# Reordering the projections between the levels of a gated linear attention, and joining its two program blocks into one

## The chip, the core and the metric

The kernel runs on one core of a Trainium2 chip. The metric is the device time of one execution in microseconds (us). The engines are TensorE (PE; PEld is its weight load), VectorE (DVE), ScalarE (ACT), GpSimd (POOL) and SyncE (SP). Each works through its own list of instructions in order and waits on semaphores that the others raise.

## The reference

x has 8 sequences of 1024 tokens with 128 features. Two sublayers are added to it, each between two layer norms:

```python
def attention(x):                      # 8 heads of 64
    xn = layernorm(x) * gamma + beta
    q, k, v = heads(xn @ Wq), heads(xn @ Wk), heads(xn @ Wv)
    alpha = sigmoid(heads(xn @ Wa + ba))
    k = k / max(norm(k), 1e-12)
    for t in tokens:                   # S is 64x64 per head
        S = alpha[t][:, None] * S + k[t][:, None] * v[t][None, :]
        o[t] = S.T @ q[t]
    return concat(o) @ Wo + x

def mixture(x):                        # 8 experts, 2 chosen, 176 wide, and a shared one, 352 wide
    c = top2_of_softmax(x @ gate_w.T)  # weights normalized, times 2.5
    y = sum(c[e] * ((silu(x @ w_gate[e]) * (x @ w_up[e])) @ w_down[e]) for e in range(8))
    return y + (silu(x @ sw_gate) * (x @ sw_up)) @ sw_down

x = x + layernorm(attention(layernorm(x)))
x = x + layernorm(mixture(layernorm(x)))
```

## The kernel before

The 8192 tokens are 16 groups (NG) of 512 (GT), two groups to a sequence. The kernel has two halves, each a program block of its own (`with nc.Block()`): first the attention of all groups, then the mixture of all groups. A block ends on all engines before the next begins.

**Attention.** The recurrence is computed by levels. A group has 4 head pairs in two halves c = 0, 1 of two pairs i = 0, 1 each; a half has 7 levels l = 0 to 6 for runs of 1, 2, 4, ... 64 tokens. At a level TensorE multiplies keys with queries for both pairs (`level`, lines 741 to 763: L750 is level 0, L753 level 1, L757 levels 2 to 4, L760 levels 5 and 6) in tiles of 64 by 64 of the array. VectorE then multiplies queries and keys of a pair with the products of gates over a run (`update`, L1042), which the next level of that pair reads, and merges the scores of a level below 5 into the block AC (`merge`, L1056 and L1067). ScalarE spreads AC into the score tile AT (`spread`, L892) and places levels 5 and 6 in it (`place`, L883). The first level of the next half reuses the accumulator bank of level 5, and so waits for the placement of level 5. GpSimd multiplies queries with gates (`one_run`, L967), multiplies gates over runs (`gate_products`, L980), and does the roots of the norms (`roots`, L464 to L468, and `key_norms`, L986).

Between the levels TensorE does the other items of the work, in an order written by hand, `BESIDE[c, l]`: those that come behind level l of half c, as (kind, offset of the group, number). The kinds are

- k, q, a, v: projections of 128 columns, each three matmuls (`split3`, L327 to L329) on the whole array of 128 by 128, fp32 split into a high and a low part;
- s: the squares of keys summed by head (L716), l: the router's logits (L711), w: scores times values (L779), kv: keys times values (L723), all in tiles of 128 by 64;
- f: queries times states (L794), 64 by 64;
- o: the output projection (L335); r, x, t: transposes (L731, L704), 128 by 128.

`LEADING` stands ahead of the first group, `TAILING` behind the last. All items but w, f and o write in turn to two accumulator banks PJ. `bank_free(i)` waits, before item i, until item i - 2 has been read: by VectorE for v, s and kv, by ScalarE for the others. ScalarE goes through the same lists (`take`), in the same order: k, q and a are copied out there (L841 with the squares L843, L851, L857), and between them stand the spreads, the placements, and the normalizations `apply` (L473): XHAT, the coming group, behind the items of (0, 2), when GpSimd's roots are there; XH2, the tokens fed to the router (`fed_tiles`), behind those of (0, 3); OSUM, the attention's output, behind those of (1, 3). The spread of half 1 stands ahead of the a in (1, 5), the placement of level 5 ahead of the items of level 6, that of level 6 of half 1 behind them.

```python
if i < 2:
    return
kind, g, n = items[i - 2]
...
else:
    pe.wait_ge(s.act_evac, nth_taken[items[i - 2]])
```

**Mixture.** Each group has 14 units of 128 hidden columns (3 of them the shared expert's), 96 in the last: `hidden` makes G and U (three matmuls each), ScalarE the Silu, VectorE the products, ScalarE and GpSimd the rounded and the low part, and `down` adds the unit to Y three units later. The first thing on TensorE is the transposes of the routing weights; beside the first units stand the output projection and the router of the last group.

Of the kernel before, what the change touches and what calls it, by code (L numbers as in the profile page):

```python
# [27 lines left out]
P = 128  # L28
# [34 lines left out]
class AttentionSems:  # L63


    def __init__(self, sem):
# [40 lines left out]
        self.wdh_ready = sem("wdh_ready")  # L107
        self.all = [self.link, self.plink, self.in_stat, self.in_root, self.out_stat, self.out_root, self.x2_stat,
# [4 lines left out]
                    self.exp_done, self.sel_ready, self.guh_ready, self.k_squared, self.wdh_ready]  # L113
# [145 lines left out]
def build(nc, x, Wq, Wk, Wv, Wa, ba, Wo, gamma, beta, gate_w, w_gate, w_up, w_down, sw_gate, sw_up, sw_down,  # L259
# [4 lines left out]
    with top:  # L264
# [56 lines left out]
        def norms(s):  # L321
            return Norms(nc, s, ST, MV, VE, RS, HALF)

# [92 lines left out]
        att = ExitStack()  # L416
        with att:
# [95 lines left out]
            def of_fours(p, h, at, cols, first):  # L513
# [25 lines left out]
            TAILING = [("r", NG - 1, 2), ("r", NG - 1, 3), ("w", NG - 1, 2), ("x", NG - 2, 0), ("w", NG - 1, 3), ("kv", NG - 1, 1),  # L539
# [120 lines left out]
            with nc.Block() as block:  # L660
                @block.sync
                def _(sp):
                    opening_loads(sp)

                @block.tensor
                def _(pe):
                    def bank_free(i):

                        if i < 2:
                            return  # L670
                        kind, g, n = items[i - 2]
                        if kind == "v":
                            pe.wait_ge(s.v_scaled, g * NT + n + 1)
                        elif kind == "s":
                            pe.wait_ge(s.n_read, g * NP_ + n + 1)
                        elif kind == "kv":
                            pe.wait_ge(s.s_step, s_all(g, n))
                        else:
                            pe.wait_ge(s.act_evac, nth_taken[items[i - 2]])

                    def project(it):

                        kind, g, n = it
                        i = at_item[it]
                        bank = PJ[i % 2]
                        bank_free(i)
                        if kind in "kqa":
                            if n < 2 and g:
                                pe.wait_ge(s.xl_ready, g)
                            w, cols = "qkva".index(kind), slice(n * P, (n + 1) * P)  # L690
                            last = split3(bank[:, :], WH[:, w, cols], WL[:, w, cols], XH[:, g % 2, :], XL[:, g % 2, :])
                        elif kind == "v":
                            toks = slice(n * P, (n + 1) * P)
                            if g == 0 and n == 0:
                                pe.wait_ge(first.w_low, 4)
                            last = split3(bank[:, :], XH[:, g % 2, toks], XL[:, g % 2, toks], WH[:, 2, :], WL[:, 2, :])
                        elif kind in "xt":
                            if kind == "x":
                                pe.wait_ge(s.xh2_ready, g + 1)
                            else:  # L700
                                pe.wait_ge(s.xhat_ready, g)
                            src = XH2 if kind == "x" else XHAT
                            for t in range(NT):
                                last = nc.tensor.transpose(bank[:, t * P:(t + 1) * P], src[:, t, :], ident[:, :])  # L704
                        elif kind == "l":
                            pe.wait_ge(s.act_evac, nth_taken["x", g, 0])
                            if g == 0:
                                pe.wait_ge(load_c, (1 + 2 * NP_) * 16)
                            for t in range(NT):
                                for b in range(0, P, CB):  # L710
                                    last = nc.tensor.matmul(bank[b:b + CB, t * E:(t + 1) * E], XT2[:, t * P + b:t * P + b + CB], GW[:, :], start=True, stop=True)  # L711
                        elif kind == "s":
                            pe.wait_ge(s.k_squared, g * NP_ + n + 1)
                            for t in range(NT):
                                for b in range(0, P, CB):
                                    last = nc.tensor.matmul(bank[b:b + CB, t * 2:t * 2 + 2], KSQ[:, n % 2, t * P + b:t * P + b + CB], SELH[:, :], start=True, stop=True)  # L716
                        elif kind == "kv":
                            pe.wait_ge(s.act_evac, nth_taken["r", g, 2 * n + 1])
                            for j in range(2):
                                for t in range(kv_tiles(g)):  # L720
                                    for h in range(2):
                                        head = (2 * n + j) * 2 + h
                                        last = nc.tensor.matmul(bank[h * DH:(h + 1) * DH, (j * NT + t) * DH:(j * NT + t + 1) * DH],  # L723
                                                                KTOK[:, j, t, h * DH:(h + 1) * DH], V[:, t, head * DH:(head + 1) * DH],
                                                                start=True, stop=True)
                            last.then_inc(s.kv_done, 1)
                            return
                        else:
                            pe.wait_ge(s.up, up(g, n // 2, NL - 1, n % 2))
                            for t in range(NT):  # L730
                                last = nc.tensor.transpose(bank[:, t * P:(t + 1) * P], Z[:, n, K, t * P:(t + 1) * P], ident[:, :])  # L731
                        last.then_inc(s.proj_done, 1)

                    def level(g, c, l, i):
                        p, sz, bank = 2 * c + i, LEVELS[l], bank_of(g, c, l)
                        if l == 0:
                            pe.wait_ge(s.act_evac, max(nth_taken["k", g, p], nth_taken["q", g, p]))
                        else:
                            pe.wait_ge(s.up, up(g, c, l - 1, i))
                        if l >= 2:  # L740
                            pe.wait_ge(s.merged, mg(g, c, l - 2))
                        elif half(g, c):
                            pe.wait_ge(s.placed, pl(g, c - 1, l + BLOCKS))
                        for t in range(NT):
                            for b in range(0, P, CB if l < BLOCKS else 2 * sz):
                                for h in range(2):
                                    cols, n = slice(t * P + b, t * P + b + CB), (i * NT + t) * HC
                                    if l == 0:
                                        out = bank[b:b + CB, h, n:n + HC]
                                        last = nc.tensor.matmul(out, keys(p, h, cols), of_fours(p, h, 0, cols, True), start=True, stop=True)  # L750
                                    elif l == 1:
                                        out = bank[b:b + CB, h, :].rearrange("p (x n) -> p x n", x=2)[:, :, n:n + HC]
                                        last = nc.tensor.matmul(out, keys(p, h, cols), of_fours(p, h, 2, cols, False), start=True, stop=True)  # L753
                                    elif l < BLOCKS:
                                        out = bank[b:b + CB, h, n:n + HC]
                                        seconds = queries(p, h, cols).rearrange("p (m two s) -> p m two s", two=2, s=sz)[:, :, 1, :]
                                        last = nc.tensor.matmul(out, keys(p, h, cols), seconds, start=True, stop=True)  # L757
                                    else:
# [5 lines left out]
                    def within_tiles(g, p):  # L764

                        c, i = p // 2, p % 2
                        if i == 0:
# [3 lines left out]
                            if half(g, c):  # L771
                                pe.wait_ge(s.ot_ready, half(g, c))
# [42 lines left out]
                    for it in LEADING:  # L815
                        project(it)
# [777 lines left out]
```

## Time and profile before

| | before |
|---|---|
| median of 3 runs | 1300.12 us (1299.5 to 1301.6) |
| profiled execution | 1305.49 us |
| its span, first to last instruction | 1303.7 us |
| mean granted TensorE clock | 0.986 |
| share of the span busy: PE, PEld, DVE, ACT, POOL | 96%, 77%, 76%, 64%, 67% |
| instructions | 50178 |

The profile is of one execution. Busy times are shares of the span; a matmul's end is modelled and reaches into the next one's start, so that the distance from one start to the next tells more than a duration. Times in the rows are from the span's start. A bracket at the end of a row is the idle time of the engine before it, and what ended it. Attention runs up to about 778, the mixture from 779 on.

### The profile page before, as it was taken

Reading aid. Unit: us, or ns where it says so; the run is one execution under the profiler, and the core shown is the slowest. Engines: PE = TensorE matmul, PEld = TensorE weight load, DVE = VectorE, ACT = ScalarE, POOL = GpSimd, SP = SyncE. Lnnn points to the kernel's source line nnn. Section 1 sums busy time; section 2 is a strip of 40 time slices with the busy share of each in tenths; the row PEclk is TensorE's granted clock in tenths of the full one; section 3 lists DMA queues with packets and bytes.
Section 4 is the critical chain, followed back from the end, with each engine's and each line's share of the span. In section 5 each row is a group of like instructions: output and inputs, shape, how many; then the busy total and the mean of one; then the engine's idle time right before and its main releaser. Section 6 shows DMA issues by size and latency. Waiting matters only on the chain. (4 is left out here: it accounts for less than half of the span.)

```text
span 1303.7 us, 50178 instructions
## 1 busy us (share of the span) xinstructions
PE 1253.9 (96%) x21288; PEld 999.1 (77%) x21288; DVE 987.9 (76%) x2139; ACT 829.0 (64%) x1533; POOL 873.1 (67%) x948
## 2 busy tenths in 40 slices
PE   5999999999999999999999979999999999999998
PEld 3777787787777788778877867777777777777776
DVE  4789798887888988988888867687666666666665
ACT  5466767667766665766766644666666666666664
POOL 5466577568558657756855875677777776777775
PEclk9899999999999999999999969999999999999999
DMA  8000000000000000000000000000000000000000
GB/s 233 31 4 4 4 4 4 3 4 4 4 4 4 4 4 4 4 3 4 4 3 4 3 3 1 1 9 9 9 9 17 9 9 9 9 9 9 10 9 17
DMA packets 18126, 15.86 MB, mean 12 GB/s; under 512 B 2816, under 2 KB 15472, under 8 KB 17904
## 3 DMA queue, kind: packets, MB, share of 16 engines
q1 hardware_dynamic: 17904, 12.65, 3.4%
q8 instruction: 170, 2.79, 0.9%
q14 instruction: 52, 0.43, 0.1%
HBM read 8.45 MB, written 4.19 MB: 10 GB/s over the span
## 5 line engine op out<-in xcount | busy, mean ns | idle before, releaser
L1441 POOL TENSOR_TENSOR HGL<-HG,HGH 128x512 fp32r<-128x512 f32 x222 | 288.1, 1302 | 148.7 <-ACT HGH L1374 147.2
L1042 DVE TENSOR_TENSOR Z<-Z,TT 128x512 f32<-128x512 f32 x384 | 263.8, 727 | 34.6 <-PE L L760 24.5
L1478 DVE TENSOR_TENSOR TU<-SG,U 128x512 f32<-128x512 f32 x176 | 120.1, 682 | 128.0 <-PE U L329 69.2
L1418 ACT ACTIVATE SG<-G 128x512 f32<-128x512 f32 x224 | 133.3, 595 | 112.1 <-PE G L329 111.9
L1374 ACT ACTIVATE HGH<-HG 128x512 fp32r<-128x512 f32 x224 | 140.6, 627 | 36.8 <-DVE HG L1482 32.5
L1482 DVE TENSOR_TENSOR HG<-TU,C 128x512 f32<-128x512 f32 x176 | 120.9, 687 | 6.1
L757 PEld LDWEIGHTS L<-Z 64*64 64x64 f32 x6144 | 103.0, 138 | 25.9 <-DVE Z L1042 19.4
L841 ACT ACTIVATE Z<-PJ 128x512 f32<-128x512 f32 x64 | 38.4, 601 | 128.1 <-PE PJ L329 128.1
L757 PE MATMUL L<-Z 64*64 64x32 f32 x6144 | 114.0, 223 | 5.0 <-DVE Z L1042 3.7
L967 POOL TENSOR_TENSOR Z<-Z,AL 128x512 f32<-128x512 f32 x64 | 87.4, 1376 | 43.4 <-ACT Z L851 24.1
L1067 DVE COPY_PREDICATED AC<-MASK,L 128x512 f32<-128x512 uint32 x128 | 109.7, 857 | 0.0
L465 POOL TENSOR_SCALAR VAR<-MVA 128x4 f32<-128x4 f32 x47 | 16.8, 357 | 134.7 <-DVE MVA L453 132.4
L986 POOL TENSOR_TENSOR RN<-N,HALF 128x16 f32<-128x16 f32 x32 | 96.9, 3029 | 10.2 <-DVE N L1073 10.2
L980 POOL TENSOR_TENSOR TT<-TT 128x256 f32<-128x256 f32 (+2 forms) x192 | 93.6, 487 | 15.1
L327 PE MATMUL PJ<-XH,WHL 128*128 128x512 f32 x192 | 95.7, 498 | 7.6 <-DVE XL L653 2.3
L1311 PE MATMUL Y<-HGH,WDL 128*128 128x512 f32 x224 | 91.0, 406 | 4.0 <-POOL HGL L1441 2.7
L327 PE MATMUL G<-XH,WHL 128*128 128x512 f32 x224 | 94.6, 422 | 0.0
L327 PE MATMUL U<-XH,WHL 128*128 128x512 f32 x224 | 89.3, 399 | 0.6 <-DVE TU L1478 0.5
L328 PE MATMUL U<-XL,GUH 128*128 128x512 f32 x224 | 89.0, 398 | 0.0
L328 PE MATMUL G<-XL,GUH 128*128 128x512 f32 x224 | 88.5, 395 | 0.0
L329 PE MATMUL G<-XH,GUH 128*128 128x512 f32 x224 | 88.2, 394 | 0.0
L1312 PE MATMUL Y<-HGL,WDH 128*128 128x512 f32 x224 | 88.2, 394 | 0.0
(204 smaller groups left out, 3134.2 us busy)
## 6 DMA issues: line engine op xcount, KB each, us to landing
out<-X SPq DMA_DIRECT2D x15, 256.0 KB, 2.3
GUR<-in_L_ffn_w_gate SPq DMA_DIRECT2D x1, 704.0 KB, 16.7
GUR<-in_L_ffn_w_up SPq DMA_DIRECT2D x1, 704.0 KB, 7.0
WD<-in_L_ffn_w_down SPq DMA_DIRECT2D x1, 704.0 KB, 4.6
X<-in_L_attn_x SPq DMA_DIRECT2D x2, 256.0 KB, 3.6
Z<-in_L_attn_Wk SPq DMA_DIRECT2D x1, 256.0 KB, 3.1
Z<-in_L_attn_Wa SPq DMA_DIRECT2D x1, 256.0 KB, 4.1
Z<-in_L_attn_Wq SPq DMA_DIRECT2D x1, 256.0 KB, 4.3
```

What stands on the lines that cost most here:

```text
L327: nc.tensor.matmul(out, wl, xh, start=True, stop=False)
L328: nc.tensor.matmul(out, wh, xl, start=False, stop=False)
L757: last = nc.tensor.matmul(out, keys(p, h, cols), seconds, start=True, stop=True)
L980: nc.gpsimd.tensor_tensor(TT[:, pair, T_AT[sz]:T_AT[sz] + GT // sz], src[:, :, :, 0], src[:, :, :, 1], ALU.mult).then_inc(s.t_ready, 1)
L986: nc.gpsimd.tensor_tensor(RN[:, c, :, :].rearrange("p t h -> p (t h)"), N2[:, c, :, :].rearrange("p t h -> p (t h)"), HALF[:, 0:NT * 4], A ...
L1042: nc.vector.tensor_tensor(z, z, run, ALU.mult).then_inc(s.up, 1)
L1067: nc.vector.copy_predicated(out, mask, got).then_inc(s.merged, 1)
L1374: nc.scalar.activation(HGH[0:rows, n % RING, :], HG[0:rows, n % RING, :], ACT.Copy).then_inc(s.hgh_done, 1)
L1418: nc.scalar.activation(SG[0:rows, n % 2, :], G[n % 2][0:rows, :], ACT.Silu).then_inc(s.silu_done, 1)
L1441: nc.gpsimd.tensor_tensor(HGL[0:rows, n % RING, :], HG[0:rows, n % RING, :], HGH[0:rows, n % RING, :].bitcast(F32), ALU.subtract).then_inc ...
L1478: nc.vector.tensor_tensor(TU[:, n % 2, :], SG[:, n % 2, :], U[n % 2][:, :], ALU.mult).then_inc(s.tu_done, 1)
L1482: nc.vector.tensor_tensor(HG[:, n % RING, :], TU[:, n % 2, :], C[g % 2][:, :], ALU.mult).then_inc(s.hg_done, 1)
```

## The change

It has two parts. The items between the levels are put in another order, so that items which use the array in the same tile shape stand next to each other more often. And the two halves become one program block: `attention()` and `mixture()` return one function for each engine, and the engine's list is the first followed by the second. Four waits stand where the blocks met (`gates_free`, `others_free`, `buffers_free`, `output_free`), two semaphores are added for them (`gul_half`, `gul_ready`), and the first two units' gate products, `gate(0)` and `gate(1)`, are made in the attention's tail, ahead of the last two placements' products (w 2 and w 3). In the tail x stands behind kv; ScalarE's `fed_tiles` of the last but one group stands behind the last transposes' copies; a Silu on one column stands beside the last group.

```diff
                       (0, 1): [("k", 0, 2), ("w", -1, 3), ("kv", -1, 1)],
-                      (0, 2): [("k", 0, 3), ("s", 0, 2), ("q", 0, 2)],
-                      (0, 3): [("q", 0, 3), ("s", 0, 3)],
+                      (0, 2): [("s", 0, 2), ("k", 0, 3)],
+                      (0, 3): [("q", 0, 2), ("q", 0, 3), ("s", 0, 3)],
...
-                      (1, 2): [("k", 1, 0), ("l", -2, 0), ("a", 1, 0)],
+                      (1, 2): [("l", -2, 0), ("k", 1, 0), ("a", 1, 0)],
...
-                      (1, 5): [("q", 1, 1), ("s", 1, 1), ("a", 1, 1)],
-                      (1, 6): [("a", 1, 2), ("a", 1, 3)]}
+                      (1, 5): [("q", 1, 1), ("s", 1, 1)],
+                      (1, 6): [("a", 1, 1), ("a", 1, 2), ("a", 1, 3)]}
...
-            TAILING = [("r", NG - 1, 2), ("r", NG - 1, 3), ("w", NG - 1, 2), ("x", NG - 2, 0), ("w", NG - 1, 3), ("kv", NG - 1, 1),
+            TAILING = [("r", NG - 1, 2), ("r", NG - 1, 3), ("w", NG - 1, 2), ("w", NG - 1, 3), ("kv", NG - 1, 1), ("x", NG - 2, 0),
                        ("l", NG - 2, 0), ("f", NG - 1, 1)]
...
                     for it in TAILING:
+                        if it[0] == "w" and it[2] == 2:
+                            meanwhile(pe)
                         beside(it)
...
-                            if (c, l) == (1, BLOCKS) and it[0] == "a":
+                            if (c, l) == (1, BLOCKS) and it[0] == "s":
                                 spread(g, c)
                             take(it)
...
+                        if (g, c, l) == (NG - 1, 1, 0):
+                            nc.scalar.activation(WARM[:, :], HALF[:, 0:1], ACT.Silu)
...
-                        elif (g, c, l) == (NG - 1, 1, BLOCKS):
-                            fed_tiles(NG - 2)
                     for it in TAILING:
+                        if it[0] == "w" and it[2] == 2:
+                            fed_tiles(NG - 2)
                         take(it)
...
+            def gates_free(pe):
+                pe.wait_ge(A.placed, pl(NG - 1, 1, BLOCKS))
+                pe.wait_ge(A.gul_half, 1)
+            def others_free(pe):
+                pe.wait_ge(A.gul_ready, 1)
+                pe.wait_ge(A.act_evac, nth_taken["l", NG - 2, 0])
+                pe.wait_ge(A.s_step, s_all(NG - 1, 1))
+            def buffers_free(act):
+                act.wait_ge(A.s_step, s_all(NG - 1, 1))
+            def output_free(pe):
+                pe.wait_ge(A.ot_ready, 2 * NG)
...
+            def first_gates(pe):
+                gates_free(pe)
+                gate(0)
+                gate(1)
...
+        with nc.Block() as block:
+            @block.tensor
+            def _(pe):
+                att_tensor(pe, first_gates)
+                mix_tensor(pe)
```

## Rows read from the trace of the kernel before

**Rows 1.** The page's part 1: busy us, share of the span, instructions, by engine.

```profile
PE 1253.9 (96%) x21288; PEld 999.1 (77%) x21288; DVE 987.9 (76%) x2139; ACT 829.0 (64%) x1533; POOL 873.1 (67%) x948
```

**Rows 2.** TensorE's waits from 22 to 746: us in total, times, longest.

```profile
PE L L750 <- ACT AT L883: 2.8, 15, 0.2
PE PJ L704 <- ACT XH L473: 2.2, 7, 0.4
```

**Rows 3.** ScalarE's timeline at the turn to group 4: start, duration, instruction, count, idle.

```profile
201.74 1.65 ACT L473 ACTIVATE OSUM<-OSUM,NBA,RSA 128x128 f32<-128x128 f32 x4 [0.64 <-POOL NBA L468]
...
204.31 2.11 ACT L892 ACTIVATE AT<-AC 64x1024 f32<-64x1024 f32 x2
206.45 0.69 ACT L857 ACTIVATE AL<-PJ,BA 128x512 f32<-128x512 f32 x1
207.04 1.17 ACT L883 ACTIVATE AT<-L 32x512 f32<-32x512 f32 x2
```

**Rows 4.** TensorE's timeline at that turn, and the first level of group 5.

```profile
206.46 0.50 PE L327 MATMUL PJ<-XH,WHL 128*128 128x512 f32 x1
...
207.26 0.43 PE L327 MATMUL PJ<-XH,WHL 128*128 128x512 f32 x1
...
208.35 1.14 PE L750 MATMUL L<-Z 64*64 64x32 f32 x64 [0.20 <-ACT AT L883]
...
255.15 1.14 PE L750 MATMUL L<-Z 64*64 64x32 f32 x64 [0.16 <-ACT AT L883]
```

**Rows 5.** VectorE's timeline, level 2's updates and the reading of s2.

```profile
217.90 1.32 DVE L1042 TENSOR_TENSOR Z<-Z,TT 128x512 f32<-128x512 f32 x2
...
219.74 0.15 DVE L1073 TENSOR_SCALAR N<-PJ 128x8 f32<-128x8 f32 x1
```

**Rows 6.** TensorE's timeline from level 2 to level 4 of group 4, first half.

```profile
215.25 1.14 PE L757 MATMUL L<-Z 64*64 64x32 f32 x64
216.31 0.50 PE L327 MATMUL PJ<-XH,WHL 128*128 128x512 f32 x1
...
217.98 0.50 PE L327 MATMUL PJ<-XH,WHL 128*128 128x512 f32 x1
...
218.87 1.14 PE L757 MATMUL L<-Z 64*64 64x32 f32 x64
219.95 0.50 PE L327 MATMUL PJ<-XH,WHL 128*128 128x512 f32 x1
...
220.84 0.63 PE L716 MATMUL PJ<-SELH,KSQ 128*64 128x2 f32 x16
221.41 1.14 PE L757 MATMUL L<-Z 64*64 64x32 f32 x64
```

**Rows 7.** Busy us in that stretch: PE, PEld, DVE, ACT, POOL; clock.

```profile
209.08:221.70 12.62, 12.50 (x348) 10.09 (x343) 12.59 (x29) 7.72 (x15) 11.60 (x15) 1.00 0.02 5
```

**Rows 8.** GpSimd's timeline: the query product that reads a1, and the coming group's roots.

```profile
207.22 1.41 POOL L967 TENSOR_TENSOR Z<-Z,AL 128x512 f32<-128x512 f32 x1 [0.89 <-ACT AL L857]
...
219.41 0.21 POOL L468 TENSOR_TENSOR NBA<-NBA,RSA 128x8 f32<-128x8 f32 x1
```

**Rows 9.** ScalarE's timeline: the copy of q2, and XHAT.

```profile
218.98 0.60 ACT L851 ACTIVATE Z<-PJ 128x512 f32<-128x512 f32 x1 [0.39 <-PE PJ L329]
219.65 1.65 ACT L473 ACTIVATE XHAT<-X,NBA,RSA 128x128 f32<-128x128 f32 x4
```

**Rows 10.** TensorE's timeline at the seam: w 2, and the mixture's first transposes.

```profile
769.75 1.97 PE L779 MATMUL OB<-AT,V 128*64 128x128 f32 x16 [1.38 <-issue]
...
779.22 0.88 PE L1199 MATMUL C<-ident,ROUTES 128*16 128x128 f32 x4 [1.46 <-PEq L660]
```

**Rows 11.** ScalarE's timeline at the seam: the copy of x's transposes.

```profile
772.81 0.60 ACT L868 ACTIVATE XT<-PJ 128x512 f32<-128x512 f32 x1 [2.19 <-PE PJ L704]
```

**Rows 12.** Stretches around the seam: busy PE, PEld, DVE, ACT, POOL; granted clock.

```profile
776.00:778.00 2.00, 1.76 (x46) 1.19 (x44) 1.24 (x6) 0.37 (x2) 0.00 (x0) 1.00 0.00 0
780.00:782.00 2.00, 2.00 (x6) 1.55 (x6) 0.00 (x0) 1.84 (x2) 0.00 (x0) 0.50 0.01 4
```

More of the change, by code:

```diff
@@ L413, in build, with attention @@
         FORMER, CLOSING = slice(0, BATCH), slice(BATCH, NG * NT)
-        att = ExitStack()
-        with att:
+        def attention():
+            att = ExitStack()
             WH, WL = WHL[:, 0:4, :], WHL[:, 4:8, :]
@@ L658, in opening_vector @@
                 v.wait_ge(first.cleared, 2)
[L660 to L677, printed above, removed]
-                        else:
[L679 to L706, printed above, removed]
@@ L732, in project @@
[L732 to L737, printed above, removed]
-                        else:
[L739 to L758, printed above, removed]
-                                        out = bank[b:b + sz, h, (i * NT + t) * sz:(i * NT + t + 1) * sz]
-                                        last = nc.tensor.matmul(out, keys(p, h, slice(t * P + b, t * P + b + sz)),
-                                                                queries(p, h, slice(t * P + b + sz, t * P + b + 2 * sz)), start=True, stop=True)
-                        last.then_inc(s.lv_done, 1)
@@ L1160, in build @@
-        moe = ExitStack()
-        with moe:
+                        output_tiles(s, OB[0], range(2 * n, 2 * n + 2))
+                    else:
+                        project(it)
+                opening_tensor(pe)
+                for it in LEADING:
+                    project(it)
+                for g, c, l in STEPS:
+                    for i in range(2):
+                        level(g, c, l, i)
+                    for it in plan[g, c, l]:
+                        beside(it)
+                for it in TAILING:
+                    if it[0] == "w" and it[2] == 2:
+                        meanwhile(pe)
+                    beside(it)
@@ L1348, in _ @@
-                    transpose_routing(C[0], ROUTES).then_inc(z.ct_done, 1)
-                    for n, (g, f) in enumerate(UNITS):
-                        hidden(n)
-                        if n >= LAG:
-                            down(n - LAG)
-                        if f == 4 and g:
-                            turn_output(pe, s, out_of(g - 1), g)
-                        if g < NG - 1:
-                            coming(g + 1, f)
-                        if g == 0:
-                            last_group(f)
@@ new lines, in on_tensor @@
+                others_free(pe)
+                transpose_routing(C[0], ROUTES).then_inc(z.ct_done, 1)
+                for n, (g, f) in enumerate(UNITS):
+                    hidden(n)
+                    if n >= LAG:
+                        down(n - LAG)
+                    if f == 4 and g:
+                        turn_output(pe, s, out_of(g - 1), g)
+                    if g < NG - 1:
+                        coming(g + 1, f)
+                    if g == 0:
+                        last_group(f)
@@ new lines, in mixture, with _ @@
+            return on_sync, on_tensor, on_scalar, on_gpsimd, on_vector, first_gates
+        att_sync, att_tensor, att_scalar, att_gpsimd, att_vector, freed = attention()
+        mix_sync, mix_tensor, mix_scalar, mix_gpsimd, mix_vector, first_gates = mixture(*freed)
+        with nc.Block() as block:
+            @block.sync
+            def _(sp):
+                att_sync(sp)
+                mix_sync(sp)
+            @block.tensor
+            def _(pe):
+                att_tensor(pe, first_gates)
+                mix_tensor(pe)
+            @block.scalar
+            def _(act):
+                att_scalar(act)
+                mix_scalar(act)
+            @block.gpsimd
+            def _(pool):
+                att_gpsimd(pool)
+                mix_gpsimd(pool)
+            @block.vector
+            def _(v):
+                att_vector(v)
+                mix_vector(v)
```

1293 lines of the change are left out of this document (677 added, 616 removed).

## The prediction

> **What bounds the kernel now.** I read the page first: TensorE is busy for 96% of the span [rows 1]. Then the waits of TensorE in the attention half: it hardly waits for anybody, and the longest sum, 2.8 us in 15 waits, is the wait of a group's first level for a placement [rows 2]. Read alone these two say that TensorE is the bound, and that whatever shortens its queue shortens the kernel. So I went on to the timelines of all engines over one group of tokens (items numbered as in the code, group 4, its first level at 208.35) and asked at each step how long its releaser had been done. Nothing has more than some tenths of a microsecond to spare, and at three places it is another engine that sets the pace.
>
> First, the turn from one group to the next. ScalarE comes out of its OSUM normalization late and is then busy without a gap: copies, the spread of 2.11, the copy of gate product ("a",1,1), the placement of level 5, two more gate copies [rows 3]. The group's first level starts only when that placement is done: 0.20 idle before 208.35 [rows 4].
>
> Second, levels 2 and 3 of the first half. TensorE starts level 3 at 218.87; VectorE's two updates of level 2, which level 3 reads, end at 219.22 (start 217.90, 1.32 for both), the first some 0.6 earlier [rows 5, 6]. The second pair's matmuls begin half a level in, at about 219.35. So VectorE is only some 0.1 to 0.2 ahead, and it is busy back to back from the group's first update at 209.08 on: 12.59 of 12.62 us [rows 7]. The three items k2, s2, q2 that TensorE does before level 3 cost nothing as long as they fit under this.
>
> Third, GpSimd. From the moment that ScalarE hands over ("a",1,1) (207.14) it works without a gap, and the roots of the coming tokens' norms leave it at 219.62 [rows 8]; ScalarE's XHAT starts at 219.65, right behind [rows 9].
>
> **The change, part by part.** *The turn between groups.* ("a",1,1) moves from behind level 5 to behind level 6, so all three gate items stand in a row. In ScalarE's queue the spread keeps its place (it was ahead of the a, it is now ahead of the s, which ScalarE doesn't take), but the placement of level 5 now stands ahead of the copy of a1. The start of ScalarE's run doesn't move, since it comes from VectorE's statistics through GpSimd. So: spread to 206.42, placement 1.17 less an overlap of 0.1 to 207.5, copy of a1 0.69 to 208.2 [rows 3]. The third gate item uses the accumulator bank of the first (banks alternate and are freed two items later), so it can't start before 208.25, where it started at 207.26 before. It takes 0.80, as the item of 206.46 does, and the group's first level follows at 209.05 instead of 208.35 [rows 4]. The placement, for which that level waited, is now early, and this gives nothing. Price: 0.7 at each of 15 turns, 10.5 us. Bounds: 0.4 if the chain ahead of ScalarE's run moves up by 0.3, 0.8 if the third item's first weight load shows after its wait; 6 to 12 us.
>
> *Levels 2 and 3.* s2 goes ahead of k2, and q2 goes behind level 3, beside q3. All times from here with the 0.7 of the turn, which shifts TensorE and VectorE alike. Level 2 starts at 215.95 and ends after 1.06; s2 0.57, k2 0.89: TensorE is ready for level 3 at 218.5 [rows 6]. VectorE's updates end at 219.3 and 219.9 [rows 5]. So TensorE stands for 0.8, runs level 3 from 219.35 to 220.55, and only then does q2, which was hidden before. q2's bank is that of s2, which VectorE reads at 219.74 to 219.89, now 220.6 [rows 5]: 0.1 more. Then q2 0.80, q3 0.80, s3 0.57. Level 4 would start at 222.8, where 221.41 + 0.7 = 222.1 is the old place.
>
> s3 has to wait as well. Its bank is that of q2, and ScalarE copied q2 at 218.98, ahead of XHAT; now q2's copy comes behind XHAT, which waits for GpSimd's roots [rows 9]. GpSimd got a1 1.05 later, so the roots come between 219.6, if it makes that up, and 220.7; I take 220.3, nearer the later, since the run has no gap to give. XHAT 1.65, copy of q2 0.6: 222.55, against 222.25 when TensorE is ready for s3. Level 4 then starts at 223.2, 1.1 behind its shifted place; some 0.4 to 0.5 of this comes back, since the transposes of item x, which waited up to 0.4 for ScalarE in 7 groups [rows 2], no longer do. I take 0.6 for a group and 15 groups (the first has no such tight chain): 9 us. Bounds: 0.25, where GpSimd is not late at all and x gives back most, and 1.1, where the roots come at 220.7 and nothing comes back; 4 to 16 us.
>
> *The other moves.* l ahead of k0 and a0 saves a wait for a bank and a switch, but the level behind it waits for VectorE's updates, which run back to back from the states on; I cost it at nothing. The cover is VectorE's chain down to OSUM's statistics; if that cover were gone it would save 0.4 a group. The Silu table load set beside the last group lies in idle time of ScalarE, which has no projections of a next group to copy there; without that cover it is one table load, once. Two semaphores come in, no DMA moves: SyncE's two lists only stand behind one another. x behind kv in the tail is counted below.
>
> *One block.* The wait ahead of the last placements' products (1.38) is filled with the first six gate matmuls, and the 1.46 between the halves goes, which is what the sequencers took to end one block and begin the next [rows 10]. x now stands directly ahead of l, so l waits for x's copy of 0.60 and the hand-overs around it, 0.8 [rows 11]. 1.38 + 1.46 - 0.8 = 2.0 at the same clock. The granted clock was 1.00 (2.4 GHz) in the stretch 776 to 778, as the first half ended, and 0.50 (1.2 GHz) from 780 to 782, after the gap [rows 12]. If it doesn't fall, those 2 us would take 1; I take 0.8 of it, and 2.5 for the upper bound, where the matmuls put in rise it sooner as well. Gain 2.8, bounds 1.5 and 4.5.
>
> Sum: 10.5 + 9 - 2.8 = 16.7 us. The profiled execution took 1305.49 for a span of 1303.7, so 1322.2 by its own time; the median of the runs shown is 1300.12, 5.4 lower, and gets 1316.8.
>
> **The rivals.** *TensorE is the bound as the page says, and the kernel gets faster.* By the rows, k2, s2, q2 take 2.56 (216.31 to 218.87) and q3, s3 1.46; after the change, without any wait, they would take 0.57 + 0.89 + 0.80 + 0.80 + 0.57 = 3.63: 0.39 less [rows 6]. Three such places in a group give 1.2, over 15.5 groups 18 us, and with the block 1279. For it: TensorE waits little. Against it: the releasers above. It decides if VectorE's update of level 2 ends more than 0.8 earlier than I have it, and ScalarE's copy of a1 is done a microsecond earlier. What a place in the row costs is seen in the rows: a projection between two items of another tile shape takes 0.89, next to one of its own shape 0.80 [rows 4, 6]. The Trainium skill (TensorEngine Tiling (Array Packing), Key Properties) says why: changing the tiling mode drains TensorE. By that rule alone this change is a gain in every group, and the time would be the 1279 of this rival; the rows agree that a switch costs something, but put other engines' ends in the place of it.
>
> *The moves cancel and only the block counts*: 1300.1 - 2.8 = 1297.3. It needs VectorE and ScalarE to move up with TensorE at both places.
>
> *Only the turn costs*, since q2 finds room: 1300.1 + 10.5 - 2.8 = 1307.8; this lies in my forecast's range.
>
> *All bounds bad*: GpSimd's lateness is passed on whole, 12 + 16 - 1.5: 1326.6, and more if a VectorE operation is stretched as well.
>
> **How the numbers follow.** My forecast, slower by the sum with its bounds (6 + 4 - 4.5 = 5.5 to 26.5: 1305.6 to 1326.6), gets 0.75; faster with TensorE as the bound 0.10; only the block 0.06; between them and my range (1298 to 1305) 0.04; beyond 1326.6 0.05. A range of 1300 to 1328 leaves out the first two and a part of the last two: under 2 in 10. 0.2%, 2.6 us, is about what a measurement of this kernel can tell from no change; the second rival lies at this bound and is shared out. Slower 0.81, same 0.06, faster 0.13.
>
> **What would show it.** A wait of the third gate item for ScalarE's copy of a1, about 1 us, in each group, and the next group's first level some 3.5 behind the end of level 6, where it was 1.9 (206.46 to 208.35); the wait of level 5's placement gone. Idle time of 0.8 ahead of level 3 with VectorE's update as its releaser; s3 behind ScalarE's copy of q2, itself behind XHAT. A distance from group 4's first level to group 5's of about 48.1 us instead of 46.80 [rows 4]. At the seam no gap, and the clock high through it. I am wrong if TensorE's waits stay at some tenths and the groups get shorter, or if GpSimd starts the gate products no later, relative to the first level, than before.

## The result and the profile after

The changed kernel takes 1330.68 us (median of 4 runs, 1327.81 to 1334.40) where the kernel before took 1299.81 (4 runs, 1298.22 to 1301.60): ratio 1.0239, 95% interval 1.0208 to 1.0270. It is slower, by 31 us. The forecast was 1317 with a range of 1300 to 1328: the sign was right, the size half of what came, and the result lies outside the range.

The profiled execution took 1334.40 for a span of 1332.6, 28.9 more than the span before. Part 1 of its page, where [rows 1] stood:

```profile
PE 1254.0 (94%) x21288; PEld 1007.8 (76%) x21288; DVE 1017.3 (76%) x2139; ACT 833.9 (63%) x1534; POOL 862.6 (65%) x948
```

TensorE has the same 21288 matmuls and the same busy time, to 0.1 us. It doesn't work more, it stands more. Taking the start of each half's first level out of TensorE's timeline gives where: from a first half's to the second half's start (half 0) the sum over 16 groups rose from 387.64 to 406.67, from there to the next group's start (half 1, 15 turns) from 335.39 to 351.26, what follows the last half's start fell from 558.42 to 552.78, and the start is 0.33 earlier: 19.0 + 15.9 - 5.6 - 0.3 = 29.0. So there are three terms, and they are the three of the forecast (9, 10.5, -2.8), each 1.5 to 2.1 times as large in these two executions.

The waits of TensorE from 22 to 780 (sum, times, longest), where [rows 2] stood:

```profile
PE PJ L327 <- ACT AL L856: 17.7, 14, 1.5
PE L L755 <- DVE Z L1042: 12.7, 17, 0.8
PE PJ L714 <- ACT Z L850: 6.1, 15, 2.4
PE PJ L327 <- DVE S L1101: 3.2, 13, 0.3
```

The first is the third gate item's wait for the copy of a1, once a turn; the second is level 3's wait for VectorE's update of level 2; the third is s3's wait for the copy of q2; the fourth is the wait of k3, behind s2 now, for VectorE to read kv's bank. The first and the fourth are new; of the second there were 1.2 us in 2 waits before, of the third 1.6 in 5. The wait of a group's first level for the placement, the largest before, is gone, as is that of x for XH.

**The turn.** All engines' timeline at the turn to group 4, as [rows 3, 4]:

```profile
207.05 1.65 ACT L474 ACTIVATE OSUM<-OSUM,NBA,RSA 128x128 f32<-128x128 f32 x4 [0.94 <-POOL NBA L469]
...
209.56 2.12 ACT L891 ACTIVATE AT<-AC 64x1024 f32<-64x1024 f32 x2
...
211.77 1.19 ACT L882 ACTIVATE AT<-L 32x512 f32<-32x512 f32 x2
...
212.14 0.39 PE L329 MATMUL PJ<-XH,WHL 128*128 128x512 f32 x1
...
212.98 1.27 ACT L856 ACTIVATE AL<-PJ,BA 128x512 f32<-128x512 f32 x2
...
213.72 0.50 PE L327 MATMUL PJ<-XH,WHL 128*128 128x512 f32 x1 [1.19 <-ACT AL L856]
...
214.61 1.14 PE L748 MATMUL L<-Z 64*64 64x32 f32 x64
```

ScalarE runs in the order that was forecast: spread, placement, copies. TensorE has a1 and a2 in the two banks by 212.4 and stands 1.19 us for the copy of a1; the third item then needs 0.89 until the first level. From OSUM's start to that level it is 7.56 us; before it was 6.61 (208.35 - 201.74 in [rows 3, 4]).

**Levels 2 to 4.** (The item ("k", 0, 3), which the prediction calls k2, is k3 here.) TensorE's timeline in group 6, where the clock stayed at 1.00, as [rows 6]:

```profile
321.58 1.14 PE L755 MATMUL L<-Z 64*64 64x32 f32 x64
322.65 0.63 PE L714 MATMUL PJ<-SELH,KSQ 128*64 128x2 f32 x16
323.48 0.50 PE L327 MATMUL PJ<-XH,WHL 128*128 128x512 f32 x1 [0.20 <-DVE S L1101]
...
325.21 1.26 PE L755 MATMUL L<-Z 64*64 64x32 f32 x64 [0.75 <-DVE Z L1042]
326.48 0.50 PE L327 MATMUL PJ<-XH,WHL 128*128 128x512 f32 x1
...
328.36 0.63 PE L714 MATMUL PJ<-SELH,KSQ 128*64 128x2 f32 x16 [0.21 <-ACT Z L850]
328.92 1.14 PE L755 MATMUL L<-Z 64*64 64x32 f32 x64
```

and the other engines' rows there, as [rows 5, 8, 9]:

```profile
324.43 1.32 DVE L1042 TENSOR_TENSOR Z<-Z,TT 128x512 f32<-128x512 f32 x2
...
325.94 0.20 POOL L469 TENSOR_TENSOR NBA<-NBA,RSA 128x8 f32<-128x8 f32 x1
326.18 1.65 ACT L474 ACTIVATE XHAT<-X,NBA,RSA 128x128 f32<-128x128 f32 x4 [0.43 <-POOL NBA L469]
...
327.74 1.05 ACT L850 ACTIVATE Z<-PJ 128x512 f32<-128x512 f32 x2
```

Level 3 starts with VectorE's first update (0.75 idle; 0.8 was forecast), q2 and q3 follow it in the open, and s3 waits for a copy that stands behind XHAT, which stands behind GpSimd's roots.

**What was not forecast.** In group 4, 10 us behind the turn above, TensorE's clock is halved for 10 us. Stretches from level 2's side items on (busy us of PE, PEld, DVE, ACT, POOL with instructions; granted clock; DMA share; GB/s), as [rows 7]:

```profile
222.00:225.00 3.00, 2.11 (x59) 1.49 (x51) 3.00 (x10) 0.60 (x2) 2.70 (x5) 1.00 0.00 0
225.00:230.00 5.00, 4.92 (x74) 3.82 (x76) 3.25 (x7) 2.96 (x7) 3.01 (x6) 0.50 0.02 5
...
235.00:238.00 3.00, 3.00 (x81) 2.66 (x80) 2.03 (x3) 2.38 (x5) 2.61 (x6) 0.96 0.00 0
```

TensorE was busy for 2.11 of the 3 us ahead, and from 225.0 on the clock is at 0.50 (1.2 GHz) in the middle of a full queue. There are six such falls between 60 and 750 us in this execution, five of 3.4 us and this one of 10.2; the kernel before has none between 42 and 755. This group's first half took 29.04 us, undisturbed groups 24.9 to 25.1. Four of the six begin, to within a microsecond, with the start of level 3, behind its wait of 0.75 to 0.77 (at 177.2, 225.0, 422.95 and 569.75). The two others begin at 603.9, behind a stall in the middle of a level for which the trace names no engine, and at 658.5, behind the turn's wait:

```profile
602.09 0.31 PE L758 MATMUL L<-Z 64*32 64x32 f32 x10 [0.90 <-issue]
...
656.63 0.51 PE L327 MATMUL PJ<-XH,WHL 128*128 128x512 f32 x1 [1.39 <-ACT AL L856]
```

**The seam.** TensorE's timeline, as [rows 10]:

```profile
802.58 0.78 PE L327 MATMUL G<-XH,WHL 128*128 128x512 f32 x1
...
805.38 1.97 PE L777 MATMUL OB<-AT,V 128*64 128x128 f32 x32
...
809.41 0.64 PE L709 MATMUL PJ<-GW,XT 128*64 128x8 f32 x16 [0.78 <-DVE S L1101]
...
811.02 0.60 PE L1224 MATMUL C<-ident,ROUTES 128*16 128x128 f32 x4
```

The gate products fill the place of the 1.38, the 1.46 between the blocks is gone, and l waits 0.78 (0.8 was forecast; x's copy ended at 809.27, VectorE's reading of kv's bank, which the row names, at 809.34).

### The profile page after: what moved, and what is told of

Same layout as the page of the kernel before. It is cut to its first block, busy times and chain, and to the rows that moved or that the text cites. A ratio compares the mean times of both kernels' runs of the same rounds, so it can differ in the third digit from the quotient of the medians.

```text
span 1332.6 us, 50172 instructions
## 1 busy us (share of the span) xinstructions
PE 1254.0 (94%) x21288; PEld 1007.8 (76%) x21288; DVE 1017.3 (76%) x2139; ACT 833.9 (63%) x1534; POOL 862.6 (65%) x948
## 4 chain that ended last, share of the span: by engine, by line
PE 44%; DVE 20%; POOL 17%; issue 11%; ACT 8%; DMA 0%; ACTq 0%; POOLq 0%; DVEq 0%
POOL HGL L1478 6%; DVE Z L1042 5%; PE OB L335 4%; DVE AC L1067 4%; DVE AC L1056 3%; PE L L755 3%; PE PJ L327 3%; PE L L758 3%; POOL RSI L1257 2%; PE G L327 2%; PE Y L1347 2%; PE G L328 2%; PE G L329 2%; DVE S L1101 2%; PE PJ L328 2%
## 5 line engine op out<-in xcount | busy, mean ns | idle before, releaser
L1042 DVE TENSOR_TENSOR Z<-Z,TT 128x512 f32<-128x512 f32 x384 | 289.5, 794 | 19.5 <-PE L L758 9.9
L755 PEld LDWEIGHTS L<-Z 64*64 64x64 f32 x6144 | 106.3, 139 | 40.8 <-DVE Z L1042 36.0
L755 PE MATMUL L<-Z 64*64 64x32 f32 x6144 | 118.4, 225 | 17.5 <-DVE Z L1042 15.1
L967 POOL TENSOR_TENSOR Z<-Z,AL 128x512 f32<-128x512 f32 x64 | 89.3, 1405 | 62.5 <-ACT AL L856 38.9
L986 POOL TENSOR_TENSOR RN<-N,HALF 128x16 f32<-128x16 f32 x32 | 93.8, 2931 | 23.4 <-DVE N L1073 23.4
L466 POOL TENSOR_SCALAR VAR<-MVA 128x4 f32<-128x4 f32 x47 | 16.7, 356 | 134.8 <-DVE MVA L454 132.4
L980 POOL TENSOR_TENSOR TT<-TT 128x256 f32<-128x256 f32 (+2 forms) x192 | 89.8, 468 | 15.1
```

The source lines that it names most:

```text
L1042: nc.vector.tensor_tensor(z, z, run, ALU.mult).then_inc(s.up, 1)
```

## The experiments

Three theories were written down. *One*: three separate terms that add up; at the turn the order of ScalarE's queue, at levels 2 and 3 the order against VectorE plus falls of the clock that come from TensorE's idle time ahead of level 3, and the gain of the block. *Two*: one loop through GpSimd, late from a1 on, to which both moves contribute, so that the parts don't add. *Three*: TensorE's own switches of tile shape. All ratios are to the kernel before on the same chip, with their 95% intervals; "half 0" and "half 1" are the sums explained above, and "falls" those of the clock inside the attention, from the second group to the start of the last half, in the one execution that was profiled.

**e1, a1 back behind level 5**

```diff
-                      (1, 5): [("q", 1, 1), ("s", 1, 1)],
-                      (1, 6): [("a", 1, 1), ("a", 1, 2), ("a", 1, 3)]}
+                      (1, 5): [("q", 1, 1), ("s", 1, 1), ("a", 1, 1)],
+                      (1, 6): [("a", 1, 2), ("a", 1, 3)]}
```

> The changed kernel with one item put back: the gate product a1 again behind level 5. Theory 1 (the terms are separate): the turn between groups costs 0.9 to 1.0 us in each of 15 turns of the changed kernel, since the third gate item waits for ScalarE's copy of the first; putting it back gives 14 to 16 us, 1315 to 1317 where the changed kernel has 1331, and TensorE's waits for the copy of a gate product (17.7 us in 14 waits) are gone. Theory 2 (one loop through GpSimd): the lateness of a1 is also what makes levels 2 and 3 slow, so that this one item gives back nearly all, 1300 or less. Theory 3 (TensorE's own switches are the price): one more switch per group, so 0 to 3 us slower.

1315.40 us, 1.0112 (1.0087 to 1.0137). Half 1 falls to 337.68, half 0 stays at 403.50; there are five falls, three of them beginning with level 3 and two behind stalls in the middle of a level (0.78 and 0.74). In its waits of TensorE that for a1's copy is gone, the placement's is back, level 3's stays:

```profile
PE L L755 <- DVE Z L1042: 14.3, 17, 2.5
PE PJ L714 <- ACT Z L850: 5.9, 13, 2.5
PE L L748 <- ACT AT L882: 2.7, 14, 0.2
```

The turn is a term of its own, of half 1 alone.

**e2, levels 2 and 3 back**

```diff
-                      (0, 2): [("s", 0, 2), ("k", 0, 3)],
-                      (0, 3): [("q", 0, 2), ("q", 0, 3), ("s", 0, 3)],
+                      (0, 2): [("k", 0, 3), ("s", 0, 2), ("q", 0, 2)],
+                      (0, 3): [("q", 0, 3), ("s", 0, 3)],
```

> The changed kernel with the items of levels 2 and 3 of the first half put back: k2, s2, q2 before level 3, q3 and s3 behind it. Theory 1: gives 9 to 10 us for the order and, as the idle time of 0.75 ahead of level 3 goes and the granted clock has then no reason to fall there, up to 9 more: 1312 to 1321, with no stretch of the lower clock between 60 and 780. Theory 2 (one loop through GpSimd, a1 is the cause): gives 0 to 4, since GpSimd stays late. A clock that falls by chance, whatever TensorE does: 1320 to 1322, with falls left.

1314.22 us, 1.0100 (1.0076 to 1.0124). Now half 0 is back at 386.47, and half 1 stays at 351.66; the wait for a1's copy is 18.3 us in 14. One fall is left, at 682.9 in a second half, behind a stall of 0.89 in the middle of a level; none was expected. So the long wait at the turn, 1.5 us at most, hardly halves the clock; the falls at level 3 go with the wait ahead of it.

**e3, both back** (l is still ahead of k0 and a0)

> Both put back, so that of the new order only l ahead of k and a is left, with the one block and the first gates in the tail. Theory 1: the terms add up and the block's gain of 5 to 6 us is what is left: 1294 to 1296. If the block gains only the 2.8 of the prediction: 1297. If l ahead of k and a shortens a group by the 0.4 of a wait and a switch, 6 us less: 1288 to 1290.

1297.57 us (10 runs), 0.9977 (0.9963 to 0.9990); half 0 386.26, half 1 337.87. e1 and e2 together undo all of the loss. The one fall is again behind a stall in the middle of a level (0.90).

**e4, the block alone** (the order of before in every line of `BESIDE`)

> All items in the old order; of the change only the one block, the first gates in the tail, and x and the router's tokens moved in the tail. Theory 1: the block is worth 5 to 6 us, 1295 to 1296 where before has 1301. The prediction's size, 2.8: 1298. Against the run with l ahead of k and a (1297.6) it tells what that move alone is worth: within 1 us if VectorE covers it.

1296.86 us (10 runs), 0.9980 (0.9968 to 0.9992): a gain of 2.6 us, 1.0 to 4.2, and not the 5 to 6 that the profiled executions had suggested. Beside it e3's 0.9977 shows l ahead of k0 and a0 to be worth nothing that can be measured, as the prediction had it.

**e5, the order alone** (two blocks)

> The new order of the items, in two blocks as before. Theory 1 (order and block are separate): the changed kernel without the block's gain, 1335 to 1337 where before has 1301. If the block's joining is itself part of the loss: below 1331.

1334.84 us, 1.0266 (1.0238 to 1.0295), with five falls, all beginning with level 3. From e4's ratio as the base, the turn is (1.0100 - 0.9980) x 1300 = 15.6 us and the levels (1.0112 - 0.9980) x 1300 = 17.2; with the block's -2.6 they give 30.2, where 31.1 was measured; the two moves without the block give 32.8, where this run shows 34.6. Each of these carries 2 to 4 us either way, and within that the parts add: theory two falls. A link between the moves is there, but small, and through which engine it goes the runs don't show: an undisturbed even group's half 0 takes 24.5 before, 24.6 with the turn alone (e2), 24.8 with the levels alone (e1) and 25.05 with both.

**e6, the placement behind a1's copy** (the changed order, ScalarE's queue alone)

```diff
-                        place(g, c, BLOCKS)
+                        if c == 0 or g == NG - 1:
+                            place(g, c, BLOCKS)
...
+                        if (c, l) == (1, NL - 1) and it == ("a", g + 1, 1):
+                            place(g, c, BLOCKS)
```

> The changed order, a1 behind level 6, but on ScalarE the placement of level 5 of the second half stands behind the copy of a1 instead of ahead of it. Theory 1, that the turn's loss is ScalarE's queue order and nothing that TensorE does: gives the same 14 to 16 us as putting the item back, 1315 to 1317. Rival, that the loss comes from a1's later place on TensorE: 0 to 4 us, since the item stays where it is.

1312.36 us, 1.0087 (1.0066 to 1.0109); half 1 337.31, where it was 335.39 before and 351.26 in the changed kernel. TensorE's list is that of the changed kernel, and nearly all of the turn's loss is gone: it was two instructions in the order of ScalarE's queue. Theory three falls for the turn. The time is below the 1315 to 1317 that were expected, as half 0 fell too, from 406.67 to 398.8, with three falls in it in place of five, and level 3 starting 3.41 behind level 2 in place of 3.65 (medians of 15 groups).

**e7, the k behind s2 made twice** (three matmuls more, written over by the three that follow, in TensorE's idle time ahead of level 3)

```diff
+                        if (kind, n) == ("k", 3):
+                            split3(bank[:, :], WH[:, w, cols], WL[:, w, cols], XH[:, g % 2, :], XL[:, g % 2, :])
```

> The changed kernel with work added: TensorE makes the projection k3 ahead of level 3 twice in a row into the same bank, 0.7 us more in each of 16 groups, into the time in which it stands waiting for VectorE. Theory of the clock (the idle time ahead of level 3 lets the granted clock fall now and then, at some 1.2 us for each stretch): most falls between 60 and 780 vanish, and the kernel gets 4 to 9 us faster for more work, 1322 to 1327. Rival (the falls come by chance, or from the other waits): the added work is hidden and the time stays, 1330 to 1333, with as many falls. If the idle time isn't really free: 5 to 11 slower.

1328.98 us, 1.0224 (1.0200 to 1.0247). No fall is left, though there is more work and the waits at the turn stand (19.2 us in 15). But the gain of 4 to 9 us that was expected didn't come: the time is not to be told from the changed kernel's, and half 0 is 401.48. Level 3 starts 3.66 behind level 2, as without the added work; k3, however, is done 0.7 later, and on ScalarE its copy stands ahead of XHAT and the copy of q2, so that s3's wait grows to 9.8 us in 24.

**e8, the block without the early gates** (`gate(0)` and `gate(1)` at the mixture's start)

> As the run with the block alone, but the first two units' gate products are made at their old place, in the mixture, and not in the tail. Theory: the block's gain has two parts, the gap between the blocks with the clock that falls in it (3 to 4 us) and the gates in the wait ahead of the last placements' products (1.4 to 2): 1297 to 1298. If the gates alone keep the clock up through the tail: 1299 to 1301. If they do nothing: as the run with the block alone.

1296.62 us (10 runs), 0.9980 (0.9966 to 0.9994), the same as e4: the gain is that of the joined block; what the gates fill at the last placements is not measurable, where 1.4 to 2 us had been expected.

**e9, as e4, with q2 ahead of s2 behind level 2**

```diff
-                      (0, 2): [("k", 0, 3), ("s", 0, 2), ("q", 0, 2)],
+                      (0, 2): [("k", 0, 3), ("q", 0, 2), ("s", 0, 2)],
```

> The kernel with one block and the order of before in the loop, but level 2 of the first half followed by k3, q2, s2 in place of k3, s2, q2: one switch of tile shape and one wait for a bank less in each of 16 groups, and all three items still ahead of level 3. If what the switches cost on TensorE sets the time there, about 0.4 us a group less than the kernel with one block alone (1296.9): 1290 to 1292. If VectorE's updates of level 2 set the start of level 3, the gain ends in a longer wait of TensorE ahead of level 3, and the time stays at 1295 to 1299. I expect the second.

1295.60 us (10 runs), 0.9973 (0.9961 to 0.9985), not to be told from e4. One switch less, with all three items still ahead of level 3, brings half 0 without the first group from 363.3 to 362.0: under 0.1 us a group. Level 3 starts 3.44 behind level 2 where it was 3.62, but level 4 then 2.65 behind level 3 where it was 2.55 (medians of 15 groups), and TensorE's waits for the updates grow from 1.2 us in 2 to 2.1 in 7. This is the most that items in the order of their shape are worth at this place (one wait for a bank goes too), and it is the version with the lowest ratio.

**e10, as e6, with XHAT behind the copies of q2 and q3**

```diff
-                    if (c, l) == (0, 2):
+                    if (c, l) == (0, 3):
```

> The changed kernel with the placement of level 5 behind the copy of a1 in ScalarE's queue (1312.4 when run alone) and, added to it, ScalarE's XHAT behind the copies of q2 and q3 instead of ahead of them. If s3's wait for the copy of q2 (6.1 us over 15 groups in the changed kernel) lies on the path, it goes and the time falls by 1 to 5 us, to 1307 to 1311. If level 4 waits for something else in any case, or the later XHAT delays item x and the coming level, the time stays at 1311 to 1314 or rises.

1316.73 us, 1.0141 (1.0113 to 1.0169): slower than e6. In e6's waits of TensorE stands

```profile
PE PJ L714 <- ACT Z L850: 6.1, 14, 2.5
```

and in e10's

```profile
PE PJ L702 <- ACT XH L474: 6.7, 14, 0.6
...
PE PJ L714 <- ACT Z L850: 2.2, 7, 0.3
```

s3's wait is mostly gone, but XH, behind the later XHAT, is late for x: the stall has moved from one item to another, and is larger. It went the way of the expectation's second branch, further than that had it.

**e11, one matmul more** (only the first of e7's three)

```diff
+                        if (kind, n) == ("k", 3):
+                            nc.tensor.matmul(bank[:, :], WL[:, w, cols], XH[:, g % 2, :], start=True, stop=True)
```

> The changed kernel with one matmul more in each k3 (0.24 us of TensorE in the idle time ahead of level 3; its product is overwritten by the next one, which starts the bank anew). With a whole k3 repeated the granted clock no longer fell in the attention half. If idle time ahead of level 3 of 0.5 instead of 0.75 us is enough for that, the falls go, the added matmul costs nothing, and the time is 1320 to 1326. If not, some falls remain and it is 1327 to 1334.

1325.54 us, 1.0207 (1.0186 to 1.0228). No fall in the profiled execution's attention behind its start. TensorE's timeline in group 6:

```profile
319.00 0.63 PE L716 MATMUL PJ<-SELH,KSQ 128*64 128x2 f32 x16
319.82 0.50 PE L690 MATMUL PJ<-XH,WHL 128*128 128x512 f32 x1 [0.20 <-DVE S L1103]
320.16 0.39 PE L327 MATMUL PJ<-XH,WHL 128*128 128x512 f32 x1
...
321.57 1.26 PE L757 MATMUL L<-Z 64*64 64x32 f32 x64 [0.55 <-DVE Z L1044]
```

The wait ahead of level 3 is 0.55 instead of 0.75, level 3 starts 3.64 after level 2 as without the matmul (325.21 - 321.58 = 3.63), and the stretches of group 4 that had half the clock have all of it:

```profile
222.00:225.00 3.00, 2.25 (x54) 1.59 (x49) 3.00 (x10) 0.56 (x1) 2.79 (x4) 1.00 0.00 0
225.00:230.00 5.00, 4.77 (x166) 3.99 (x170) 3.74 (x8) 4.40 (x11) 4.42 (x7) 1.00 0.02 5
```

**e12, the changed kernel again, beside e9 to e11**

> The changed kernel as it is, on the same chip as the three others, for comparison: 1327 to 1334, with three to seven falls of the granted clock in the attention half.

1330.01 us, 1.0239 (1.0216 to 1.0262), three falls in the profiled execution, all beginning with level 3, in groups 9, 11 and 15; the first profile had its four there in groups 3, 4, 8 and 11. Half 0 without the first group: 364.0 before, 374.4 in e11, 381.5 here and 383.5 in the first profile. So the order at levels 2 and 3 costs 374.4 - 364.0 = 10.4 us at full clock, and the falls another 7 and 9 in the two profiled executions. By the medians the matmul gives 4.5 us; the two intervals overlap a little, so that sum is the less certain one. The mean granted clock of all executions, seam and all, goes the same way: 0.984 to 0.991 in the changed kernel's eight, 0.992 to 0.993 in e7's four, 0.994 to 0.996 in e2's; e11's four, 0.989 to 0.994, reach into the first range.

## Why the prediction missed

*What bounds the kernel*: right. TensorE's 96% was no bound; VectorE's update, ScalarE's queue and GpSimd's roots each set the start that they were said to set. The rule weighed in the prediction (the Trainium skill, TensorEngine Tiling (Array Packing), Key Properties: a change of the tiling mode drains TensorE) stood behind the rival in which a group saves 0.39 at each of three places. At one of them e9 saves one switch and one wait for a bank: level 3 comes 0.18 earlier (which of the two gives it, the run doesn't show), but under 0.1 is left at the end of the half, and nothing that the times can tell.

*Where the miss lies*: 31.1 us came where the sum had 16.7. Of the 14.4 between, 5.1 are the turn's, 8.2 the levels', 0.2 the block's; 0.9 is within the noise of the runs.

*The turn, 0.7 at each of 15*: the mechanism was right, the size not: 15.6 us by the runs, 15.9 in the trace, 1.06 a turn in the mean and 1.01 in the median, beyond the upper bound of 12. From OSUM's start to the first level 7.31 was forecast and 7.56 came. "Placement 1.17 less an overlap of 0.1" was the wrong part: the placement starts 0.09 after the spread's end (211.77 against 211.68) and the copy 0.02 after the placement's, so nothing overlaps. "It takes 0.80" was 0.89: the item of 206.46 that gave the 0.80 has another projection behind it, the third gate item has a level, of another tile shape, and its last matmul stands 0.33 ahead of that level (214.28 to 214.61) in place of 0.24. The prediction's own 0.89 was the figure to take; the weight load of its upper bound shows no part in it (213.72 to 214.06, where the item of 206.46 has 0.33).

*Levels 2 and 3, 0.6 a group*: "TensorE stands for 0.8" was 0.75, but in part by luck. The turn doesn't shift TensorE and VectorE alike: level 3 was to start 3.40 behind level 2 and starts 3.65 behind it (median of 15 groups; 3.42 in e1, where the turn is put back), and k3's wait of 0.20, which the sum leaves out, kept the idle time what it was said to be. s3's wait for q2's copy, 0.3 in the forecast, was 0.21 in the group shown. What comes back at x, 0.4 to 0.5, was put into every group, though [rows 2] count 7 of them: from level 4's start to level 5's the seven even groups behind the first, in which x had waited, went from 3.88 to 3.30, the odd ones stayed at 3.08 (medians), so that 0.27 comes back in the mean. At full clock the term is 10.4 against 9, within its bounds. The step that failed is a silent one: durations at 2.4 GHz were put into a stretch to which 0.8 us of idle time was being added, and a change of the clock was given no term. The falls make the term 17.2 by the runs, above its upper bound of 16.

*The block, -2.8*: the size was right, -2.6 (-4.2 to -1.0) in e4, its parts not. That the early gates fill the 1.38, half of the forecast's gain, was seen in the trace, but without them the time is the same (e8); so the size came out with some luck, and what the 2.6 consists of is not shown. The profile's 5.6 overstates it, as the profiled execution of before had half the clock for 20.5 us ahead of the seam (755.5 to 776; [rows 12] show only the stretch after it and the one behind the gap) and was itself 5.4 above its median.

*The range*: "all bounds bad" gave 1326.6, and two of three terms went past their bad bound. The turn's was made with an overlap that isn't there; the levels' held no change of the clock, though [rows 12] showed the clock at half behind idle time.

*The signs named ahead* came as listed, though the clock, 0.98 from 805 to 812 at the seam, was at 0.50 from 800 to 805, just ahead of it: the wait of the third gate item (1.19; "about 1"), the first level 3.73 behind level 6's first gate item (210.88 to 214.61; "some 3.5"), 0.75 ahead of level 3, s3 behind q2's copy. An undisturbed group (group 6) takes 48.35 from first level to first level where it took 46.81: 1.54 more, forecast 1.3.

## What to carry to other kernels

Before items are put next to each other by shape, ask of each who reads it and where that reading stands in the other engine's queue: here two of ScalarE's instructions in the wrong order cost 15 us, while a switch saved on TensorE brought under 0.1 us a group where VectorE sets the pace. An item that is taken from in front of a wait doesn't only come later itself; the idle time that it leaves can cost TensorE's clock, and then everything behind it. Price each such hole twice, at both levels of the clock.

## What the runs showed of the hardware

**The clock fell behind holes of under a microsecond.** The changed kernel stands 0.20 and 0.75 us between level 2 and level 3 of each group, TensorE is 94% busy over the span, and the clock fell six times in one execution and three times in another. Over all six profiled executions that have the hole of 0.75 unfilled (after, e1, e5, e6, e10, e12), 19 of 23 falls begin with level 3, between 0.1 us ahead of its start and 1.0 behind it. With one matmul put into the hole (e11), or three (e7), it didn't fall in the attention. The few falls elsewhere, those of e2 and e3 too, come behind a stall of 0.74 to 0.90 in the middle of a level, for which the trace names no engine, and one behind a turn's wait of 1.39. The Trainium skill (TensorE: Matmul & The Clock Gate, A second HAM failure mode: psum-queue depth-cycling) tells of a kernel in which frequent short idle times between groups of matmuls made the clock swing between its two levels; the trace here agrees. Why one group falls and the next, with the same waits, doesn't, the runs don't show.

**A VectorE update that starts behind one of GpSimd's products takes up to 1.84 us in place of 0.69.** VectorE's page total rose by 29.4 us with the same 2139 instructions. Its costliest group by line and shape over 22 to 740, a stretch that holds fewer groups of the slower kernel (instructions, busy us, mean ns, idle time ahead), was before

```profile
L1042 DVE TENSOR_TENSOR Z<-Z,TT 128x512 f32<-128x512 f32 x370 | 253.0, 724 | 33.9 <-PE L L760 23.8 <-PE L L757 9.5 <-PE L L753 0.3
```

and after

```profile
L1042 DVE TENSOR_TENSOR Z<-Z,TT 128x512 f32<-128x512 f32 x350 | 264.2, 795 | 17.7 <-PE L L758 8.6 <-PE L L755 8.5 <-PE L L751 0.2
```

In the changed kernel's timeline of group 6, a pair that takes 1.32 at 324.43 takes 2.36 beside two of GpSimd's query products:

```profile
336.27 2.54 POOL L967 TENSOR_TENSOR Z<-Z,AL 128x512 f32<-128x512 f32 x2
...
337.60 2.36 DVE L1042 TENSOR_TENSOR Z<-Z,TT 128x512 f32<-128x512 f32 x2
```

Over the whole trace the updates of that group with hardly any GpSimd work beside them take 0.69 us. Those that share over half of their time with an L967 take 1.40 in the mean (37 of them). Which of the two starts first goes with it: nine that begin ahead of the product take 0.69, and the 28 others, all but one begun behind it, end 0.55 us behind the product's end. In the kernel before only 11 share their time so, nine of them begin ahead and take 0.68 to 0.72, and two end 0.55 behind the product. Both moves have a part in it: 19 such updates take over 1 us in e1 and 13 in e2, 28 in the changed kernel. The Trainium skill (SBUF — State Buffer, SBUF: two separate sides) says that VectorE with two operands in SBUF and a GpSimd instruction that reads SBUF take a shared pair of ports in turn, whole instructions at a time; the trace agrees. The starts of the levels don't show it: from level 4 of half 0 to the next half's first level the odd groups take 10.64 us before and 10.65 after; the even ones, in which x no longer waits, 11.44 and 10.87.
